# Copying the last z tile's 32 rows through DRAM, and turning gathered rows a quad or two later

**Trace summary.** The page is one execution under the profiler, slowest core; times in us unless marked ns, Lnnn a source line. Parts: engine busy times, 40 slices in busy tenths (PEclk is TensorE's granted clock), DMA queues, the critical chain, the costliest instruction groups (busy, mean ns, idle before and its releaser), DMA issues.

```text
span 643.2 us, 13763 instructions
## 1 busy us (share of the span) xinstructions
PE 610.9 (95%) x6028; PEld 168.3 (26%) x6028; DVE 549.6 (85%) x531; ACT 147.8 (23%) x134; POOL 441.5 (69%) x455
## 2 busy tenths in 40 slices
PE   8879999999999999999989999999999998999998
PEld 4323222222222222222222222222222222222222
DVE  7998999989888998899968998888998887788761
ACT  5583666600005501640010000000000000100003
POOL 6777777777777777777777777777777777770000
PEclk9989999999999999999989999999999999999999
DMA  6516200120000010010110000001100000000000
GB/s 208 177 47 227 80 19 13 46 64 14 14 16 14 14 47 15 15 46 12 47 32 14 14 14 14 16 14 21 23 14 15 14 14 15 15 17 17 1 2 1
DMA packets 19996, 22.92 MB, mean 36 GB/s; under 512 B 8776, under 2 KB 16664, under 8 KB 19680
## 3 DMA queue, kind: packets, MB, share of 16 engines
q1 hardware_dynamic: 5440, 14.40, 6.7%
q0 software_dynamic: 14336, 7.37, 6.6%
q10 hardware_dynamic: 160, 0.28, 0.1%
HBM read 20.91 MB, written 0.06 MB: 33 GB/s over the span
## 4 chain that ended last, share of the span: by engine, by line
POOL 64%; issue 20%; PE 15%; DMA 1%; DVE 0%; ACT 0%; DVEq 0%
POOL rows L652 64%; PE u_ps L1022 4%; PE z_ps L1034 4%; PE shared_ps L924 3%; PE shared_ps L930 1%; PE u_ps L930 1%; PE u_ps L924 1%; DMA rows<-tables,ids_sb 0%; DVE prod L873 0%; DMA prod<-ids_first 0%; PE u_ps L1016 0%; PE u_ps L1073 0%; PE shared_ps L1007 0%; ACT h_sb L778 0%; PE shared_ps L938 0%
## 5 line engine op out<-in xcount | busy, mean ns | idle before, releaser
L652 POOL DMA_INDIRECT rows<-tables,ids_sb x448 | 440.7, 984 | 137.8 <-issue 136.2
L873 DVE TENSOR_TENSOR prod<-u_ps,e_t 128x1024 f32<-128x1024 f32 x400 | 470.5, 1218 | 70.9 <-PE u_ps L1022 43.1
L1022 PE MATMUL u_ps<-e_t,w_sb 32*128 32x512 f32 x1440 | 205.8, 641 | 20.7 <-DVE prod L873 16.6
L1034 PE MATMUL z_ps<-prod,ones 128*32 128x512 f32 x1600 | 194.6, 603 | 0.0
L1022 PEld LDWEIGHTS u_ps<-e_t,w_sb 32*128 32x128 f32 x1440 | 56.8, 183 | 158.3 <-DVE prod L873 128.1
L924 PE MATMUL shared_ps<-z_t,w_sb 128*32 128x512 f32 x728 | 87.6, 598 | 0.0
L1034 PEld LDWEIGHTS z_ps<-prod,ones 128*32 128x32 f32 x1600 | 41.7, 109 | 138.0 <-DVE prod L873 72.4
L958 PE MATMUL shared_ps<-onehot,tab 125*32 125x512 bf16 x1074 | 68.3, 381 | 4.2 <-DVE onehot L823 3.3
L823 DVE TENSOR_SCALAR onehot<-idh,row_no 125x2048 bf16<-125x2048 f16 (+1 forms) x80 | 56.4, 729 | 0.0
L708 ACT COPY z_t<-z_ps 128x512 f32<-128x512 f32 x28 | 16.4, 586 | 168.7 <-PE z_ps L1034 168.7
L739 ACT ACTIVATE far<-idh,row_no 125x2048 f16<-125x2048 f16 (+1 forms) x24 | 46.8, 1948 | 14.8 <-PE shared_ps L958 13.9
(11 more groups left out here) (56 smaller groups left out, 100.3 us busy)
## 6 DMA issues: line engine op xcount, KB each, us to landing
rows<-tables,ids_sb POOLq DMA_INDIRECT x448
idh<-ids_half SPq DMA_DIRECT2D x10, 512.0 KB
w_sb<-w SPq DMA_DIRECT2D x1, 1536.0 KB
w_sb<-w_int SPq DMA_DIRECT2D x1, 1152.0 KB, 8.7
z_t<-z_t SPq DMA_DIRECT2D x64, 16.0 KB
w_sb<-w_int SPq DMA_DIRECT2D x1, 896.0 KB, 6.0
w_sb<-hot_tables SPq DMA_DIRECT2D x1, 640.0 KB, 7.5
w_sb<-w_int SPq DMA_DIRECT2D x1, 640.0 KB, 4.1
```

The lines of the kernel that those rows point to most:

```text
L652: pool.indirect_dma_start(out=rows[:, slot, t, :], out_offset=None, in_=tables, in_offset=bass.IndirectOffsetOnAxis(ap=ids_sb[:, at:at + 1 ...
L873: dve.tensor_tensor(prod[:, n % PROD_SLOTS, 2 * half:2 * half + 2, :], u_ps[:, bank:bank + 2, :], e_i, ALU.mult).then_inc(s_prod, 1)
L1022: mm = pe.matmul(u_ps[:, half_banks(n, r), :], w_sb[E * r:E * r + E, q * P:(q + 1) * P], e_t[E * r:E * r + E, e_slot(g, QUADS[q][0]), :], ...
L1034: mm = pe.matmul(z_ps[E * unit:E * unit + E, :], ones[:, E - FPC - FPC * pos:2 * E - FPC - FPC * pos], prod[:, n % PROD_SLOTS, unit, :], s ...
```

**Old kernel.**

| what | before |
|---|---|
| median of 3 runs | 646.42 us (643.82 to 646.5) |
| the profiled execution | 645.0 us, span 643.2 us |
| TensorE matmul (PE) busy | 610.9 us, 95% of the span |
| VectorE (DVE) busy | 549.6 us, 85% |
| GpSimd (POOL) busy | 441.5 us, 69%, idle "issue" 136.2 us between its gathers |
| chain that ended last | POOL 64%, issue 20%, PE 15% |
| transfers z_t<-z_t | 64, 16.0 KB each |

**Reference program.**

```python
e = jnp.stack([tbl_0[ids[:, 0]], tbl_1[ids[:, 1]], ..., tbl_39[ids[:, 39]]], axis=1)   # 2048 x 40 x 32
vi, vj = e[:, I, :], e[:, J, :]                 # the 780 pairs i < j
z = jnp.einsum('bke,kef,bkf->bk', vi, W, vj)    # W: 780 x 32 x 32
h = jnp.concatenate([z, dense_ctx], axis=1)     # 796 columns
h = jnp.maximum(h @ W_top1 + b_top1, 0.0)       # 512
h = jnp.maximum(h @ W_top2 + b_top2, 0.0)       # 256
y = h @ W_top3                                  # 1
```

**Modification.** The copy of the 32 rows to the four quadrants was 16 transfers a group, each of 8 rows from one place in SBUF to another. Now one transfer writes the whole tile (128 rows) to a DRAM buffer, SyncE waits for it, and four transfers read 32 rows each back. And in groups 1 to 3 the turns of chunks 4 to 8 stand after quads 6, 10, 16, 22 and 30 instead of 4, 9, 15, 21 and 29; those of group 0 are left.

```diff
-    for _c, _q in [(4, 4), (5, 9), (6, 15), (7, 21), (8, 29), (9, 38)]:
+    for _c, _q in [(4, 6), (5, 10), (6, 16), (7, 22), (8, 30), (9, 38)]:
         place(_g, _q, turn(_g, _c))
...
+        s_rest_out = sem("s_rest_out")
...
             def spread_rest(g):
...
+                sp.dma_start(z_rest, z_t[:, REST_SLOT, :]).then_inc(s_rest_out, 16)
+                sp.wait_ge(s_rest_out, 16 * (g + 1))
+                rows_of = z_rest.rearrange("(u k) b -> u k b", u=FPC)[:, 0:REST, :]
                 for r in range(FPC):
-                    for u in range(FPC):
-                        sp.dma_start(z_t[E * r + REST * u:E * r + REST * u + REST, SPREAD_SLOT, :],
-                                     z_t[E * u:E * u + REST, REST_SLOT, :]).then_inc(s_rest, 16)
+                    sp.dma_start(z_t[E * r:E * r + E, SPREAD_SLOT, :], rows_of).then_inc(s_rest, 16)
...
+    z_rest = nc.dram_tensor("z_rest", (P, B), F32).ap()
```

More of the change, by code:

```diff
@@ L399, in hot_use_of, with dlrm_kernel @@
     return use("hot", HOT_LIST.index((g, HOT_IDS.index(c))))
-def dlrm_kernel(nc, tables, hot_tables, ids, ids_hot, ids_first, ids_half, dense_t, w_int, w1, w1_rest, w1_last, b1, w2,
+def dlrm_kernel(nc, tables, hot_tables, ids, ids_hot, ids_first, ids_half, z_rest, dense_t, w_int, w1, w1_rest, w1_last, b1, w2,
                 b2, w3, out):
@@ L705, in z_out @@
                     if q == TILE_ENDS[REST_TILE] and g >= 1:
-                        act.wait_ge(s_rest, 16 * FPC * FPC * g)
+                        act.wait_ge(s_rest, 16 * FPC * g)
                     act.copy(z_t[:, z_slot(g, TILE_ENDS.index(q)), :], z_ps[:]).then_inc(s_z_out, 1)
@@ L914, in layer1 @@
                     assert m == N_M1 - 1 and g < LAST
-                    pe.wait_ge(s_rest, 16 * FPC * FPC * (g + 1))
+                    pe.wait_ge(s_rest, 16 * FPC * (g + 1))
                     for at in range(0, P, E):
@@ L1003, in multiply @@
                 if n in RESTS:
-                    pe.wait_ge(s_rest, 16 * FPC * FPC * (RESTS[n][0] + 1))
+                    pe.wait_ge(s_rest, 16 * FPC * (RESTS[n][0] + 1))
                     for r in range(FPC):
@@ L1069, in _ @@
             add(ALL_QUADS - 1)
-            pe.wait_ge(s_rest, 16 * FPC * FPC * GROUPS)
+            pe.wait_ge(s_rest, 16 * FPC * GROUPS)
             for m in range(N_M1):
@@ L1185 @@
     ids_half = nc.dram_tensor("ids_half", (len(HOT_LIST), FPC * B), FP16).ap()
+    z_rest = nc.dram_tensor("z_rest", (P, B), F32).ap()
     y = nc.dram_tensor("y", (GROUPS * ROW_TILES, P), F32, kind="ExternalOutput").ap()
-    dlrm_kernel(nc, ap["tables"], ap["hot_tables"], ap["ids"], ap["ids_hot"], ap["ids_first"], ids_half, ap["dense_t"], ap["w_int"],
+    dlrm_kernel(nc, ap["tables"], ap["hot_tables"], ap["ids"], ap["ids_hot"], ap["ids_first"], ids_half, z_rest, ap["dense_t"], ap["w_int"],
                 ap["w1"], ap["w1_rest"], ap["w1_last"], ap["b1"], ap["w2"], ap["b2"], ap["w3"], y)
```

**Predicted.** TensorE was taken as the bound: 1.87 us saved in group 3, 1 to 2 us lost beside builds, the copy worth nothing. Profiled 645.0 to about 644.5 us; about 1.6 us off the 646.42 us median: 644.8 us, range 642.6 to 647.2.

**After the run.** Run time went down by 0.72%.

| | before | after |
|---|---|---|
| median | 646.42 us (643.82 to 646.88, 7 runs) | 641.5 us (640.81 to 641.96, 7 runs) |
| ratio after to before | | 0.9928, 95% interval 0.9913 to 0.9942 |
| the profiled execution, its span | 645.0 us, 643.2 us | 641.68 us, 639.9 us |
| chain that ended last | POOL 64%, issue 20%, PE 15% | PE 27%, DVE 3%, issue 1% |

The change makes the kernel 0.7% faster. The shares of the chain after add up to 31%: the page follows it no further back. The lines of the trace after that answer to the earlier trace rows, in the timeline of group 3 (start us, us, engine, line, operation, and in brackets the idle time before it and what ended it): VectorE's two products of quad 172, TensorE's multiply of quad 173 (quads counted through all groups), the one that had lost 1.87 us, and the turn of the same chunk, now after quad 22 of the group, which is quad 172.

What follows compares the result with a forecast made beforehand.

Steps and rivals of the forecast that it cites:

- The step that TensorE sets the pace: Where the change acts, TensorE sets the pace: matmuls busy 95% of the span, a quad costs about 2.9 us.
- The step that moving this turn a quad back is worth 1.87 us, up to 2.9: Group 3, turn after quad 21: moved one quad back, TensorE's 1.87 us wait goes; up to 2.9 us with later gathers.
- The step that the copy is worth nothing, as a transfer on a queue that nobody waits for: The copy's 64 transfers, 0.625 us each to issue, on a queue nobody waits for: two hops are worth nothing.
- The step that turns among one-hot builds cost 1 to 2 us: Groups 1 and 2, quads 10 and 16: two to four waits of 0.3 to 0.6 us, plus 1 to 2 us.

**Why the prediction was too high.**

The kernel got 0.7% faster, 641.5 us, because of two things that work together. The turns of group 3 (VectorE's transposes of gathered rows) stand a quad later, so the rows that GpSimd gathers may land later without holding VectorE and TensorE up; and the copy through DRAM no longer delays TensorE in the middle of the kernel, so that it is early enough to make use of that. With the copy alone the time was that of the kernel before (ratio 0.9995, interval 0.9982 to 1.0008), with the turns alone 0.9978 (0.996 to 0.9996), with both 0.9928 (0.9913 to 0.9942). The prediction said 644.8 us, 642.6 to 647.2 us: the direction was right, the gain three times too small (1.6 us from the median of 646.42 us, in place of 4.9).

- **The step that TensorE sets the pace.** It failed for the kernel before. Its chain lay on GpSimd for 64% of the span and on TensorE for 15%; TensorE's busy share of 95% says nothing on which engine is waited for last. The gathers, 448 in all, come one behind the other from 3 us to 579 us, one every 1.29 us on average, in the traces before and after alike; in the trace before the only place where it showed was one wait of VectorE of 2.35 us, before the turn after quad 21 of group 3. That wait was not a local loss of 1.87 us, as the prediction priced it, but the sign of a floor: time saved anywhere ahead of it comes back as a longer wait. Shown by the copy through DRAM with the old turns: TensorE was 3.56 us earlier at the start of group 2, three turns of group 3 then waited for rows, 4.7 us together, and the time stayed. And by the reverse: with 8 gathers left out early in the stream, which brings all later ones some 10 us forward, that same kernel fell to 640.02 us (0.9927, interval 0.9903 to 0.9952).
- **The step that moving this turn a quad back is worth 1.87 us, up to 2.9.** The mechanism was right, the size is that of the floor. From the start of that turn to the end of the span it is 101.0 us before (643.2 less 542.21) and 100.9 us with the copy alone (641.3 less 540.36), both after quad 21; after quad 22 it is 98.3 us with the whole change (639.9 less 541.56) and 98.4 us with the turns alone (639.6 less 541.25). So the move lowers the end by 2.6 us for the same landing, if TensorE is there in time. In the two traces the rows also landed sooner: the last gather of the chunk was issued at 539.19 us in both, and the turn began 3.02 us later before and 2.37 us later after. 2.6 and 0.65 us are the 3.3 us between the spans of these two executions; the medians lie 4.9 us apart. In the trace after the turn began 0.1 us after VectorE's products, so the rows came just in time: the changed kernel stands at its new floor.
- **The step that the copy is worth nothing, as a transfer on a queue that nobody waits for.** This step failed worst. It was judged by the last copy, 40 us ahead of its use, and by the absence of waits on it. But the copy of group 1 fell together with the first quads of group 2, and there VectorE got TensorE's results late: 3.48 us from the start of the multiply to the start of the product in place of 1.33, then 1.84 us of TensorE idle, then a stretch at half the granted clock, 3.5 us in all. All three traces with the copy from SBUF to SBUF (the kernel before, the turns alone, the kernel before with fewer gathers) have such late products at quad 101 or 102 (the second and third of group 2), 2.0 to 3.5 us after the multiply's start; all five with the copy through DRAM have 1.26 to 1.33 us there. The price varies: 3.5, 1.2 and 1.5 us of TensorE in the three traces; and of their twelve copies only four, the three of group 1 and one of group 0, delayed a product by 0.7 us or more. With fewer gathers, which takes the floor away, the change of the copy alone was worth 1.9 us (641.92 to 640.02 us). Sixteen reads back from DRAM did no harm (640.32 us), so it is not the count of transfers. Why copies from SBUF to SBUF make the hand-over late is open. The Trainium skill, "SBUF — State Buffer", Terms, states that DMA and engine accesses to SBUF go by separate ports and cannot conflict; no run here shows where the delay arises, and a conflict at that memory's ports would not agree with the page.
- **The step that turns among one-hot builds cost 1 to 2 us.** The waits came where they were forecast, among the builds of group 1, but were 0.7 us in all up to quad 90 (of 200), and no cost of theirs at the end could be shown: with the copy through DRAM and only group 3's turns moved, which avoids them, the kernel took 642.22 us (0.9947, interval 0.9929 to 0.9966), since VectorE's turn then waited 2.34 us for rows and TensorE stood 1.91 us behind it.

**What to carry to other kernels.**

A small wait at one place, ahead of which an engine issues without a pause from the start, can be a floor: before pricing a saving upstream, follow the chain of waits and ask when the next thing from that stream arrives; as here, a saving ahead of it may be worth nothing until the consumer is moved back or the stream forward. Two changes that are each worth little (here nothing and 0.2%) may then be worth more than their sum (here 0.7%), so try them together and one by one. A transfer that nobody waits for still has to be looked at where it runs: compare the same step of the loop with and without it in flight.

**What the runs showed of the hardware.**

- While 16 transfers of 8 rows from SBUF to SBUF were issued (0.625 us each in the median), VectorE's next product began up to 3.48 us after the start of TensorE's multiply, in place of 1.33 us; this happened in 4 of 12 such copies. The profile names "remote", "issue" or TensorE's multiply as what ended the wait, and no transfer. 16 reads of 8 rows from DRAM to the same place showed none of it, and took 6.0 us to issue in place of 11.15.
- A TensorE stop of 1.84 us, behind full work, was followed by some 3.4 us at half the granted clock: sums that take 1.92 us took 3.51. A stop of as much, 1.87 us at 542 us, was not, nor one of 2.30 us with the copy alone through DRAM.
- Between executions the stretch at half the granted clock at the start differs: 41 to 47 us in the trace of the changed kernel, about 3.4 us of it in the seven other traces; quad 12 began 1.2 to 1.8 us later in the first than in the others.
- Turns that waited for the rows of one chunk in group 3 began 2.33 to 3.02 us after its last gather was issued.
